# A later wait for stores, large transfers released by finished slots, and a rounding moved from VectorE to ScalarE

## What was changed

Four edits. The sync queue's waits for batch 1's stores and for the value stores move from ahead of the attention loop into it, in front of the feature loads of the second head group. The stores of batches 2 and 3 are issued between the feature loads of head groups 0 and 1. GpSimd's zeroing of the slot table becomes two transfers, and these and the two weight loads each wait for a number of finished slots (8, 24, 40, 56). The first of the three parts of a round's maxima is written by ScalarE, behind the exps of that slot, in place of VectorE.

```diff
+        ZERO_AT = ((0, 5, KT), (5, NT // KT, 3 * KT))
+        WEIGHTS_AT = (5 * KT, 7 * KT)
...
             store_parts(0)
             sp.wait_ge(proj_stored[0], 16 * STORES)
-            for hg in range(2):
-                load_features(0, hg)
+            load_features(0, 0)
+            store_parts(2)
+            store_parts(3)
+            load_features(0, 1)
             sp.wait_ge(v_stored[0], 16)
             for hg in range(2):
                 load_values(0, hg)
-            store_parts(2)
-            store_parts(3)
             load_maxima(0, 0, 0)
...
             store_parts(1)
-            sp.wait_ge(proj_stored[1], 16 * STORES)
-            for tile in range(VT):
-                sp.wait_ge(v_stored[tile], 16 * (B // VT))
...
                     load_maxima(b, hg, 1)
                     if not (last and hg > 0):
 
+                        if hg == 1:
+                            sp.wait_ge(proj_stored[1], 16 * STORES)
+                            for tile in range(VT):
+                                sp.wait_ge(v_stored[tile], 16 * (B // VT))
                         sp.wait_ge(p_free, group * SLOTS + 2)
...
-            pool.wait_ge(slots_ready, 1)
-            pool.dma_start(slot_x.rearrange("(p r) d -> p (r d)", p=P).rearrange("p (n c) -> p n c", c=KT * D),
-                           picked[:].unsqueeze(1).broadcast_to([P, NT // KT, KT * D])).then_inc(slots_zeroed, 16)
+            slot_rows = slot_x.rearrange("(p r) d -> p (r d)", p=P).rearrange("p (n c) -> p n c", c=KT * D)
+            for first, last, at in ZERO_AT:
+                pool.wait_ge(p_free, at + 3)
+                pool.dma_start(slot_rows[:, first:last],
+                               picked[:].unsqueeze(1).broadcast_to([P, last - first, KT * D])).then_inc(slots_zeroed, 16)
             for b in range(B):
                 pool.wait_ge(proj_stored[b], 16 * STORES)
+            pool.wait_ge(p_free, WEIGHTS_AT[0] + 3)
             pool.dma_start(w1_sb[:].rearrange("p (e h) -> p e h", e=E),
                            w1.rearrange("e d h -> d e h")).then_inc(weights_in, 16)
+            pool.wait_ge(p_free, WEIGHTS_AT[1] + 3)
             pool.dma_start(w2_sb[:].rearrange("p (m d) -> p m d", d=D),
                            w2.rearrange("e (c p) d -> p (e c) d", p=P)).then_inc(weights_in, 16)
+            pool.wait_ge(slots_ready, 1)
             pool.wait_ge(norm2_ready, B)
-            pool.wait_ge(slots_zeroed, 16)
+            pool.wait_ge(slots_zeroed, 16 * len(ZERO_AT))
...
+            def first_part(r):
+
+                act.wait_ge(s_free, read_once(u_at["unit", KT * r + KT - 1 - LEAD, 1]))
+                part = max_cols[:, r % 2].rearrange("p (e n s t) -> p n e s t", e=2, n=3, s=2)[:, 0]
+                nc.scalar.activation(part, row_max[:, r % 2].rearrange("p (s e) t -> p e s t", e=2), ACT.Identity).then_inc(max_step, 1)
...
                 if 0 <= slot + 1 < ALL_SLOTS:
                     exps(slot + 1)
+                if round_of(slot, 0) is not None:
+                    first_part(round_of(slot, 0))
...
-                if level == 0:
-                    dve.wait_ge(s_free, read_once(u_at["unit", KT * r + KT - 1 - LEAD, 1]))
-                    v.tensor_copy(part[0], whole).then_inc(max_step, 1)
-                    return
                 dve.wait_ge(max_step, 2 * r + level)
...
-                if round_of(slot, 0) is not None:
-                    split_maxima(round_of(slot, 0), 0)
```

## The program it belongs to

```python
x = L0_attn_x                                  # (B, L, D) = (4, 1024, 128)
xn = _layernorm(x, axis=-1)
s = _L0_attn_ref(xn, ...)                      # 16 heads of 8, softmax over 1024 keys
g = _silu(_L0_ffn_ref(xn, ...))                # top 2 of 8 experts, 128 -> 512 -> 128
x = x + s * g
...
qkv = (x @ Wqkv + bqkv).reshape(B, L, 3, n_heads, head_dim)
scores = jnp.einsum('bqhd,bkhd->bhqk', q, k) / math.sqrt(head_dim)
scores = scores + slopes[None, :, None, None] * bias[None, None]   # bias = -|i - j|
probs = jax.nn.softmax(scores, axis=-1)
out = jnp.einsum('bhqk,bkhd->bqhd', probs, v).reshape(B, L, D)
return out @ Wout + bout
...
w, idx = jax.lax.top_k(probs, TOP_K)           # the router of the experts
h = jax.nn.gelu(jnp.einsum('bld,edh->eblh', xn, w1) + b1[:, None, None, :], approximate=False)
out_e = jnp.einsum('eblh,ehd->ebld', h, w2) + b2[:, None, None, :]
output = jnp.einsum('ble,ebld->bld', cw, out_e)
```

## The kernel as it stood

| | before |
|---|---|
| time, median of 3 | 936.73 us (934.65 to 939.8) |
| the profiled execution's own time, its span | 935.51 us, 933.8 us |
| mean granted clock of TensorE | 0.964 |
| TensorE busy | 871.6 us (93%) |
| VectorE busy | 782.0 us (84%) |
| ScalarE busy | 686.4 us (74%) |
| GpSimd busy | 243.3 us (26%) |
| share of the chain that ended last: PE, DVE, DMA, ACT | 76%, 13%, 5%, 2% |

### Its profile

How to read it: one execution, slowest core, us unless ns; L and a number is a source line. 1 busy time by engine, 2 the same in 40 slices (tenths; PEclk the granted TensorE clock), 3 DMA queues, 4 the chain that set the end, 5 groups by cost and what they waited for, 6 DMA issues and landing times.

```text
span 933.8 us, 28148 instructions
## 1 busy us (share of the span) xinstructions
PE 871.6 (93%) x11264; PEld 502.2 (54%) x11265; DVE 782.0 (84%) x1149; ACT 686.4 (74%) x1423; POOL 243.3 (26%) x257
## 2 busy tenths in 40 slices
PE   4869699997999999999999999999999999999997
PEld 2524344443444544444444444499999954444453
DVE  7879699997899999999999999944444479999775
ACT  4802588886788888888888888855555588887874
POOL 5670000001777300000000000022222257778400
PEclk9955999999999999999999999999999999999999
DMA  8995732036835030330303032122222132111051
GB/s 188 258 415 99 227 52 56 14 67 225 244 88 118 31 67 19 53 58 13 67 4 67 9 63 45 36 61 65 65 66 66 58 83 61 32 48 43 9 138 46
DMA packets 55631, 79.93 MB, mean 86 GB/s; under 512 B 9697, under 2 KB 32774, under 8 KB 55414
## 3 DMA queue, kind: packets, MB, share of 16 engines
q1 hardware_dynamic: 45352, 51.39, 23.9%
q0 software_dynamic: 9680, 26.69, 8.6%
q10 hardware_dynamic: 490, 0.29, 0.1%
HBM read 44.97 MB, written 33.36 MB: 84 GB/s over the span
## 4 chain that ended last, share of the span: by engine, by line
PE 76%; DVE 13%; DMA 5%; issue 2%; SPq 2%; ACT 2%; DVEq 0%; ACTq 0%
PE ps L1296 25%; PE ps L1245 17%; PE ps L1223 10%; DVE row_max L982 9%; PE ps L1387 7%; PE ps L1396 7%; PE ps L1208 5%; DMA k_dram<-w_sb 2%; DMA qf<-max_dram 1%; DMA max_dram<-max_rows 1%; PE ps L1189 1%; ACT work L716 1%; PE ps L1380 1%; PE ps L1316 1%; PE ps L1172 1%
## 5 line engine op out<-in xcount | busy, mean ns | idle before, releaser
L716 ACT ACTIVATE work<-ps 128x512 f32<-128x512 f32 x1024 | 555.7, 596 | 127.8 <-PE ps L1208 76.7
L982 DVE TENSOR_REDUCE row_max<-ps 128x1 f32<-128x1024 f32 x512 | 613.3, 1221 | 36.9 <-PE ps L1208 19.0
L1223 PE MATMUL ps<-kf,qf 60*128 60x512 bf16 (+4 forms) x1536 | 345.3, 321 | 13.8 <-issue 7.1
L1245 PE MATMUL ps<-qf,kf 63*128 63x512 bf16 (+4 forms) x1536 | 338.2, 312 | 14.4 <-DMA qf<-max_dram 13.9
L1296 PE MATMUL ps<-work,vg 128*32 128x256 f32 x4096 | 329.6, 394 | 4.2 <-issue 3.3
L1245 PEld LDWEIGHTS ps<-qf,kf 63*128 63x128 bf16 x1536 | 92.0, 94 | 222.1 <-ACT work L716 178.8
L1208 PE MATMUL ps<-ahead_sb,diag 64*128 64x64 f16 x2560 | 194.4, 192 | 0.0
L1208 PEld LDWEIGHTS ps<-ahead_sb,diag 64*128 64x128 f16 x2560 | 160.4, 96 | 47.3 <-issue 3.8
L633 POOL DMA_DIRECT2D slot_y<-slot_out x71 | 38.3, 540 | 400.4 <-DVE slot_out L1133 400.2
L1223 PEld LDWEIGHTS ps<-kf,qf 60*128 60x128 bf16 x1536 | 106.8, 95 | 47.8 <-DVE row_max L982 20.9
L761 ACT ACTIVATE work<-ps,bias_cols 128x128 f32<-128x128 f32 x284 | 81.0, 368 | 63.1 <-PE ps L1387 63.1
(11 more groups left out here) (172 smaller groups left out, 438.2 us busy)
## 6 DMA issues: line engine op xcount, KB each, us to landing
qf<-q_dram SPq DMA_DIRECT2D x64, 192.0 KB, 5.3
kf<-k_dram SPq DMA_DIRECT2D x32, 192.0 KB, 6.5
vg<-v_dram SPq DMA_DIRECT2D x16, 288.0 KB, 6.9
slot_x<-picked POOLq DMA_DIRECT2D x1, 4608.0 KB, 15.2
slot_in<-slot_x SPq DMA_DIRECT2D x71, 64.0 KB, 1.8
slot_y<-slot_out POOLq DMA_DIRECT2D x71, 64.0 KB, 1.8
xn<-in_L_attn_x SPq DMA_DIRECT2D x8, 512.0 KB, 6.4
w_sb<-in_L_ffn_w POOLq DMA_DIRECT2D x2, 2048.0 KB
```

Source lines behind the costliest of these rows:

```text
L716: nc.scalar.activation(probs[:, slot % 2, h], ps[:, t % T_BANKS, :], ACT.Exp).then_inc(exp_done, 1)
L982: reduce(row_max[:, r % 2, h, qt % QT:qt % QT + 1], ps[:, pair(u):pair(u) + 2, :].rearrange("p b q -> p (b q)"), AX.X, ALU.max).then_inc(s ...
L1223: i = mm(bank[:, a - first:z - first], q[:, BEFORE if past else AFTER, :], kf[rows, hg, h // 2, a:z], start=n == 0, stop=n == len(parts_of ...
L1245: i = mm(bank[:, a - first:z - first], keys, qf[rows, hg, h // 2, AFTER if past else BEFORE, a:z], start=n == 0, stop=n == len(parts_of) - ...
```

## A guess before measuring

The prediction took TensorE to bound the kernel's long middle (119.22 of 120 us busy). Its terms summed as 936.7 - 2 - 5.8 + 1.5 = 930.4, so 930.5 us, 8 in 10 between 923 and 937.

## On the chip

The edit saved 1.4% of the run time.

The changed kernel takes 923.75 us (median of 4, 921.5 to 925.35), the kernel before, run beside it, 937.0 us (934.65 to 939.8). The ratio is 0.9864, with a 95% interval of 0.9834 to 0.9894: 1.4% faster, 13.2 us. The profiled executions' own times are 935.51 and 923.61 us, so the two traces show 11.9 us of it.

A forecast was written before the change was run, and what follows sets the result against it.

The forecast's parts named there:

- the largest term: Second hole of TensorE, 210 to 233 us: spreading GpSimd's zeroing and weight loads saves 4.8 us, plus 1 us behind it.
- The wait for the stores: First hole, 94 to 117 us: round 1's maxima, sent at about 100 us, still stand behind the stores; saves 2 us.
- the stall of 8: First hole, 94 to 117 us: if the maxima passed the stores, all 8 us would be saved.
- The rounding: All 32 rounds: ScalarE gains VectorE's cast and waits for its last reduction; charged 0.05 us a round, 1.5 us slower.
- The way to end slower: ScalarE's delay reaches TensorE whole, 32 x 0.4 = 13 us, less 7.8, giving 942 us; slower by over 0.5%: 0.09.

## Review

### Why the prediction was right, and where it was not

The forecast was 930.5 us, between 923 and 937; the kernel takes 923.75, 0.75 inside the lower edge. The direction and the largest term were right; one term had the wrong sign and one was missing, both on the same side, and the gain is twice the forecast's. That the time still fell inside the range is owed to the range's width and not to the sum.

**The main cause.** Half of the gain is the spreading of GpSimd's large transfers, each of which now waits for its own number of finished slots. Zeroing the experts' slot table and loading two weights used to start together at 217.6 us, just when two rounds' maxima had to go through DRAM to the query tile; TensorE stood for 6.0 us in all, 4.5 at most at a time, and its clock fell to 0.93 in that stretch. With that edit alone the kernel took 930.57 us against 937.33, 6.8 us less (4.5 to 9.8 by the interval), and TensorE's busy time from 210 to 233 us went from 18.06 to 22.26 of 23. The forecast had 5.8, from the busy time missing there and 1 us for the stretch behind. **That step held.**

**The wait for the stores.** The forecast said that the 12 KB of maxima, sent without waiting for batch 1's stores, would stand behind them all the same, and save 2 us and not the stall of 8. They did: sent 13.4 us earlier, they took 10.52 us in place of 1.36, and TensorE's wait went from 7.9 to 6.8. They landed at 108.19 us, 0.16 after the last of these stores. By the Trainium skill, page "DMA: Bandwidth & Descriptors", section "Queues, rings and completion order", each transfer engine takes the descriptors of one queue in their order; that the maxima landed right behind the last store agrees. When the changed kernel was altered to send the maxima ahead of the stores, they were through in 2.4 us, and the time fell by another 5.1, to 918.66. No run holds the load of the transfer engines constant and changes the order alone. Load counts as well: in the kernel before, a copy of 12 KB took 7.31 us beside GpSimd's transfers on another queue, with the engines full. The stores are shown as the cause, the order in the queue is the likelier reason. The size was 1 us and not 2, by the trace's wait and by a difference of medians that isn't clear of noise.

**The order of the stores: the missing term.** The forecast gave no time to moving two batches' stores ahead of the second head group's feature loads. It brought the start of attention from between 52.3 and 53.1 us (four traces) to between 47.7 and 50.6 (four traces), and alone it gave 2.5 us, with an interval that just reaches zero. VectorE waited 5.4 us for a store of value tiles before it could write new ones, and 2.7 in the changed kernel. From 41 to 47 us the transfer engines are full in both, yet move 205 GB/s before and 395 after: the feature loads, which filled them at a low rate, are no longer in front. That link is read from the traces; no run isolates it. The wait of 5.4 us stood in the trace of the kernel before and wasn't priced.

**The rounding: wrong in sign.** The forecast charged 1.5 us for moving the first of the three parts of the maxima from VectorE to ScalarE: VectorE isn't the bound, and ScalarE must wait for VectorE's last reduction. With this edit alone the kernel took 934.16 us against 937.33, a gain of 3.2. The charge was 0.05 us a round; from round 8 to 24 the trace lost 0.02 a round (0.36 us in 16 rounds), so this part of the reasoning held where it was made, in the middle. The step that failed is that what holds from 280 to 400 us was taken for all 32 rounds. In the last batch GpSimd works beside attention with operations of 1.9 and 2.35 us, and VectorE's cast, usually 0.17 us, took 1.68, until GpSimd's ended; the two subtractions behind it took 0.80 and 1.29. TensorE stood for 1.68 us within 4.2, and the granted clock from 840 to 860 us was 0.91, where the changed kernel has 1.00. With the rounding on ScalarE for the last 8 of 32 rounds only, the gain was 3.9 us, the whole of it. That run shows where the gain is; that it is GpSimd that holds VectorE there is read from ends that coincide within 0.05 us.

**The sum.** 6.8 (spread) + 3.5 (both queue edits) + 3.2 (rounding) = 13.5 us, and the whole change gives 13.2: the parts add up within their intervals. The forecast had 5.8 + 2 - 1.5 = 6.3: it lacked 1.0 in the spreading, 2.5 for the order of the stores and 4.7 in the rounding, and had 1 too much for the wait.

**The way to end slower**, ScalarE's delay passed on whole for 13 us, didn't happen. In the middle, in the round traced at 291.21 us of the changed kernel, ScalarE waits 0.40 us ahead of the operation, takes 0.22 for it, and the next eight exps take 4.39 us where the eight ahead took 4.66.

### What to carry to other kernels

Large transfers without a deadline belong right behind the moment when a small urgent one was needed, and a small urgent one ahead of large ones in its own queue: a wait removed at the queue's end saved about 1 us here, and sending ahead of the stores another 5.1. Price each moved operation in every stage by itself; one that is free beside an idle GpSimd can cost ten times its length beside a busy one. And when an edit changes the order of transfers, look for every engine that waits for a transfer there, not only for those that the edit names.

### What the runs showed of the hardware

- A VectorE cast of 128x16 values took 1.65 to 1.88 us in place of 0.17 when a GpSimd operation of 1.90 us had just begun, and ended within 0.05 us of it (four traces); a subtraction of two SBUF tiles did the same (up to 1.90 us), reductions from PSUM didn't.
- A transfer of 12 KB took 1.36 us from an empty queue, 10.52 behind 3 MB of stores in its own queue, and 3.3 to 7.3 with other queues' transfers or feature loads in flight.
- The transfer engines were full at 205 GB/s and at 395 GB/s in the same 6 us of two kernels: a busy share near 1 doesn't say how much is moved.
- Stops of TensorE cost more than themselves: after 1.68 us of them within 4.2 us, near 843 us, eight matmuls took 1.01 us in place of 0.57, the granted clock from 840 to 860 us being 0.91.
